# State-space scan with tail sums, mask and skip term off TensorE, and a part of the input projection between its steps

### What does this kernel compute?

```python
z, xBC, dt = split(u @ in_w)              # 384 | 384+32 | 6 heads
dt = softplus(dt + dt_bias)
xc = silu(conv4(xBC) + conv_b)            # causal, 4 taps per channel
xh, Bm, Cm = split(xc)
def step(h, inp):                         # over the tokens, per head
    h = h * exp(dt_t * A) + (dt_t * x_t) B_t
    y = h C_t
y = (ys + D * xh) * silu(z)
out = rmsnorm(y) @ out_w                  # for f and b, joined to 384
ffn = gelu(gelu(joined @ ffn_w1 + b1) @ ffn_w2 + b2)
```

### Which lines change?

- Scan: W gets the tail's sums in its first partition (a scan on VectorE, two transfers, a GpSimd copy per step), and the triangle a row of ones; the mask is multiplied into the product of B and C on VectorE; the skip term is added by VectorE when it empties the bank; GpSimd does the multiplication by silu(z). `span` uses three banks in turn.
- Twelve of the second direction's 56 blocks run between the scan's steps 0 to 3 and 6, through bank 3. ScalarE empties all x blocks and does the first tap of each convolution; B and C are convolved first. dt is turned with two transfers, not twelve.
- The first feed-forward product is done as three fp32r products with leading and rest parts.
- Loads of later weights are issued at other points.

```diff
@@ load queue
-                for h in range(NH):
-                    src = dtp6[32 * d + h:32 * d + h + 1, :].rearrange("p (b n) -> p b n", n=L)
-                    sp.dma_start(dtr[DTC(d, 0, h):DTC(d, 0, h) + NB, :], src).then_inc(S["dt_in"], 16)
+                src = dtp6[32 * d:32 * d + NH, :].rearrange("p (b n) -> p b n", n=L)
+                sp.dma_start(dtr[DTC(d, 0, 0):DTC(d, 0, 0) + NH * NB, :], src).then_inc(S["dt_in"], 16)
+            sp.wait_ge(S["dt_arg"], 3)
+            for d in range(2):
+                sp.dma_start(vrow[d], vtail[d * RD // 2:(d + 1) * RD // 2, :]).then_inc(S["dt_in"], 16)
@@ GpSimd
+            def sums(n):
+                d, b = ITS[n]
+                pool.wait_ge(S["w_made"], 2 * n + 2)
+                pool.tensor_copy(W[0:1, n % 2, :, P:L], vrow[d][:, b:b + NH * NB - NB + 1:NB, :]).then_inc(S["w_made"], 1)
+            def gate(n):
+                d, b = ITS[n]
+                pool.wait_ge(S["yd_ready"], KD * (n + 1))
+                if b == 0:
+                    pool.wait_ge(S["z_evac"], 24 if d else 12)
+                pool.tensor_tensor(CV[:, d * KD:(d + 1) * KD, b * L:(b + 1) * L], w1y[:, n % 2, :, :],
+                                   ZS[:, d * KD:(d + 1) * KD, b * L:(b + 1) * L], ALU.mult).then_inc(S["yz_ready"], 1)
-            for k in range(2 * KD):
-                pool.tensor_scalar(diag[:, k, :], ident, skipd[:, k // KD, k % KD:k % KD + 1], 1.0, ALU.mult, ALU.mult).then_inc(S["x_side"], 1)
-            for n in range(2, len(ITS)):
-                decays(n)
+            for n in range(2, len(ITS) + 2):
+                if n < len(ITS):
+                    decays(n)
+                    sums(n)
                 if n == NB:
                     tails(1)
+                if n >= 3:
+                    gate(n - 3)
+            gate(len(ITS) - 1)
...
+            pool.dma_start(FWH[:, :].rearrange("p (k n) -> p k n", n=HID), i["ffn_w1"].rearrange("(k p) n -> p k n", p=P)).then_inc(S["in_lead"], 16)
...
+                pool.tensor_tensor(FWL[:, k * HID:(k + 1) * HID], ffw1[:, k, :], FWH[:, k * HID:(k + 1) * HID], ALU.subtract)\
+                    .then_inc(S["in_rest"], 1)
@@ ScalarE
             act.wait_ge(S["ld_mamba"], 128)
+            first_tap(0, 3)
+            for m in range(3):
                 for c in range(4):
+                    evac(0, m + 3, c)
+                first_tap(0, m)
+                if m == 0:
+                    nc.scalar.activation(alog[:, :], alog[:, :], ACT.Exp).then_inc(S["dt_act"], 1)
+                    act.wait_ge(S["dt_arg"], 1)
+                    nc.scalar.activation(dte[:, :], dte[:, :], ACT.Exp).then_inc(S["dt_act"], 1)
...
@@ ScalarE, in the scan
+                    if 1 <= n <= 4:
+                        k = 2 * (n - 1) + g
+                        evac(1, 4 + k // 4, k % 4)
+                if n == 0:
+                    first_tap(1, 0)
+                if n in (2, 4):
+                    first_tap(1, n // 2)
                 if n == 6:
                     for m in range(3):
                         silu_x(1, m)
+                        gates(1, 2, m)
+                    gates(1, 2, 3)
@@ TensorE
-                for g in range(2):
-                    mm(o, later[:, :], W[:, p, 3 * g:3 * g + 3, :], start=True, stop=False, skip_group_check=True)
-                    mm(o3, identb[:, :], past_t[:, :].unsqueeze(1).to_broadcast([P, 3, L]), start=False, stop=False, skip_group_check=True)
-                    mm(o3[:, :, P:L], ones[32 * q:32 * q + 32, :], WT[32 * q:32 * q + 32, j:j + 5:2, :], start=False, stop=True, skip_group_check=True)\
-                        .then_inc(S["s_ready"], 1)
+                if j >= 3:
+                    pe.wait_ge(S["e_ready"], j)
+                mm(bank[j % 3][:, 0:3 * L], later[:, :], W[:, n % 2, 3 * g:3 * g + 3, :], start=True, stop=True).then_inc(S["s_ready"], 1)
@@ TensorE, back
-                for m in range(KD):
-                    mm(o[:, m * L:(m + 1) * L], diag[:, d * KD + m, :], CV[:, d * KD + m, b * L:(b + 1) * L],
-                       start=False, stop=False, skip_group_check=True)
@@ TensorE, the scan
             for n in range(len(ITS)):
                 if n + 1 < len(ITS):
-                    span(n + 1)
+                    span(n + 1, 0)
+                    if n < 4:
+                        project(AHEAD + 2 * n)
+                    span(n + 1, 1)
+                    if n == 6:
+                        project(AHEAD + 8)
                     turn_x(n + 1)
...
                 back(n)
+                if n == 6:
+                    project(AHEAD + 11)
@@ TensorE, feed-forward
-                    last = mm(bank[n % 4][:, 0:CH], ffw1[:, k, m * P:(m + 1) * P], BI[:, k, c * CH:(c + 1) * CH],
-                              start=k == 0, stop=k == KD - 1)
+                    mm(bank[n % 4][:, 0:CH], FWH[:, w], BIH[:, x], start=k == 0, stop=False)
+                    mm(bank[n % 4][:, 0:CH], FWH[:, w], BIL[:, x], start=False, stop=False)
+                    last = mm(bank[n % 4][:, 0:CH], FWL[:, w], BIH[:, x], start=False, stop=k == KD - 1)
@@ VectorE
+                v.tensor_tensor(GM, bank[7][:, 0:L], upto_t[:, :], ALU.mult).then_inc(S["gm_ready"], 1)
...
-            def gate(n):
+            def skip(n):
...
+                for m in range(KD):
...
+                    v.scalar_tensor_tensor(out=w1y[:, p, m, :], in0=x, scalar=skipd[:, d, m:m + 1],
+                                           in1=y, op0=ALU.mult, op1=ALU.add).then_inc(S["yd_ready"], 1)
```

More of the change, by code:

```diff
@@ L217, in build @@
         MM = area(creg, 2700, [P, 2, NH, L])
-        dtxr = area(wreg, 4608, [P, 4, DIN])
-        diag = area(XTa, 0, [P, 2 * KD, P])
+        dtxr = [area(mreg, 0, [P, 2, DIN]), area(wreg, 4608, [P, 2, DIN])]
+        w1y = area(areg, 2304, [P, 2, KD, L])
+        step_t = area(areg, 1920, [P, L])
+        GM = area(areg, 1920 + L, [P, L])
+        vtail = area(mreg, 4832, [RD, R])
+        vrow = [area(areg, TP, [1, RD // 2, R]), area(creg, 4392, [1, RD // 2, R])]
         SQ = area(big3, 0, [P, 2 * KD, T])
@@ L399, in build, with in_bank @@
         USES = [(d, c, 6) for d in range(2) for c in range(4)]
-        for d in range(2):
-            USES += [(d, c, m) for m in (3, 4, 5) for c in range(4)] + [(d, c, m) for m in range(3) for c in range(4)]
+        for d, ms in ((0, (3, 4, 5, 0, 1, 2)), (1, (3, 0, 1, 4, 5, 2))):
+            USES += [(d, c, m) for m in ms for c in range(4)]
+        AHEAD = USES.index((1, 0, 4))
         USE = {use: k for k, use in enumerate(USES)}
+        XCS = []
+        for m in (3, 0, 1, 2):
+            XCS += [("evac", 0, m + 3, c) for c in range(4) if m < 3] + [("tap", 0, m)]
+        XCS += [("evac", 1, 3, c) for c in range(4)] + [("silu", 0, m) for m in range(KD)] + [("tap", 1, 0)]
+        for m in (1, 2):
+            XCS += [("evac", 1, m + 3, c) for c in range(4)] + [("tap", 1, m)]
+        XCS += [("silu", 1, m) for m in range(KD)]
+        XC = {name: k + 1 for k, name in enumerate(XCS)}
+        def in_bank(k):
+            return bank[INBANK[k % len(INBANK)] if k < AHEAD else 3]
         def emptied_by(k):
-            d, _c, m = USES[k]
+            d, c, m = USES[k]
             if m == 6:
@@ L410, in emptied_by @@
                 return [(S["z_evac"], sum(u[2] < 3 for u in USES[:k + 1]))]
-            if d:
-                return [(S["xc_ready"], sum(u[2] in (3, 4, 5) and u[0] == 1 for u in USES[:k + 1]))]
-            return [(S["x_evac"], sum(u[2] >= 3 and (u[2] == 6 or u[0] == 0) for u in USES[:k + 1]))]
+            return [(S["xc_ready"], XC["evac", d, m, c])]
         TAIL = slice(L - 32, L)
@@ L674, in _ @@
                 pool.tensor_scalar(outw[:, k, :], outw[:, k, :], normw[:, k:k + 1], 1.0, ALU.mult, ALU.mult).then_inc(S["outw_scaled"], 1)
-            pool.wait_ge(S["bi_dve"], 6)
+            pool.wait_ge(S["y_ready"], 16)
+            pool.dma_start(FWH[:, :].rearrange("p (k n) -> p k n", n=HID), i["ffn_w1"].rearrange("(k p) n -> p k n", p=P)).then_inc(S["in_lead"], 16)
+            pool.wait_ge(S["ld_ffw"], 80)
+            pool.wait_ge(S["in_lead"], 16 * 7)
+            for k in range(KD):
+                pool.tensor_tensor(FWL[:, k * HID:(k + 1) * HID], ffw1[:, k, :], FWH[:, k * HID:(k + 1) * HID], ALU.subtract)\
+                    .then_inc(S["in_rest"], 1)
+            pool.wait_ge(S["bi_dve"], 9)
             pool.memset(SS[:, TT - 1, :], 0.0).then_inc(S["padded"], 1)
@@ L834, in _, with gates @@
                 act.wait_ge(S["inproj"], k + 1)
-                o = bank[INBANK[k % len(INBANK)]][CDT:CDT + NH, 0:2 * L].rearrange("p (b n) -> p b n", n=L)
+                o = in_bank(k)[CDT:CDT + NH, 0:2 * L].rearrange("p (b n) -> p b n", n=L)
                 to = dtp6[32 * d:32 * d + NH, :].rearrange("p (b n) -> p b n", n=L)[:, 2 * c:2 * c + 2, :]
                 nc.scalar.copy(to, o[:, :, ::-1] if d else o).then_inc(S["dt_act"], 1)
+            def gates(d, m, c):
+                k = USE[d, c, m]
```

(181 more changed lines are left out.)

138 lines of the change are left out of this document (61 added, 77 removed).

### What did one profiled run look like?

The page is one execution under the profiler, slowest core; times in us unless marked ns, Lnnn a source line. Parts: engine busy times, 40 slices in busy tenths (PEclk is TensorE's granted clock), DMA queues, the critical chain, the costliest instruction groups (busy, mean ns, idle before and its releaser), DMA issues.

```text
span 870.6 us, 13338 instructions
## 1 busy us (share of the span) xinstructions
PE 692.0 (79%) x4972; PEld 584.1 (67%) x4972; DVE 496.2 (57%) x1253; ACT 332.3 (38%) x735; POOL 248.7 (29%) x257
## 2 busy tenths in 40 slices
PE   3259899998989922844389998779949999999994
PEld 3249656566955821212278887678949999999994
DVE  2287758434210279676157868346615778877761
ACT  0034613233332112552156565405113565666551
POOL 3642432230000000002722323230460144444433
PEclk9769889998889965565599999997969999999998
DMA  8800300001000050006600000100334477777743
GB/s 214 214 1 3 110 1 1 2 1 55 1 1 0 1 140 0 1 0 166 190 4 4 4 4 6 53 21 1 129 89 182 147 228 223 212 215 225 228 115 63
DMA packets 36618, 70.80 MB, mean 81 GB/s; under 512 B 6877, under 2 KB 27576, under 8 KB 34218
## 3 DMA queue, kind: packets, MB, share of 16 engines
q0 software_dynamic: 12128, 45.63, 17.7%
q1 hardware_dynamic: 24426, 24.32, 10.2%
HBM read 59.76 MB, written 10.67 MB: 81 GB/s over the span
## 4 chain that ended last, share of the span: by engine, by line
PE 64%; DVE 16%; DMA 5%; issue 4%; ACT 3%; POOL 3%; SPq 2%; another core or an unknown queue 1%; POOLq 0%; DVEq 0%; ACTq 0%
PE bank L1595 8%; PE bank L1311 4%; PE bank L1194 3%; PE bank L1562 3%; PE bank L1566 3%; PE bank L1565 3%; PE bank L1564 3%; PE bank L1563 3%; PE bank L1284 2%; PE bank L1321 2%; PE bank L1523 2%; PE bank L1237 2%; DVE big L1743 2%; PE bank L1234 2%; DMA v_both_lead<-in_w_v 1%
## 5 line engine op out<-in xcount | busy, mean ns | idle before, releaser
L2112 DVE TENSOR_SCALAR big<-bank 128x256 f32<-128x256 f32 (+1 forms) x126 | 52.1, 414 | 61.3 <-PE bank L1566 37.2
L1094 ACT ACTIVATE big<-bank 128x256 f32<-128x256 f32 (+1 forms) x126 | 47.5, 379 | 64.0 <-PE bank L1566 44.9
L728 POOL TENSOR_TENSOR big<-big,arc 128x423 f32<-128x423 f32 (+1 forms) x48 | 37.8, 815 | 82.0 <-DVE arc L2075 82.0
L761 POOL DMA_INDIRECT total<-big,goal x32 | 54.6, 1705 | 22.7 <-ACT big L1084 13.9
L1562 PE MATMUL bank<-x_lead,w_lead 128*128 128x256 f32 x192 | 56.4, 294 | 0.0
L1565 PE MATMUL bank<-x_both,w_lead 128*128 128x256 f32 x192 | 54.5, 284 | 0.0
L1566 PE MATMUL bank<-x_both,w_rest 128*128 128x256 f32 x192 | 54.2, 282 | 0.0
L1564 PE MATMUL bank<-x_lead,w_rest 128*128 128x256 f32 x192 | 54.1, 282 | 0.0
L1563 PE MATMUL bank<-x_rest,w_lead 128*128 128x256 f32 x192 | 53.9, 281 | 0.0
L2123 DVE SCALAR_TENSOR_TENSOR big<-big 128x256 f32<-128x256 f32 (+1 forms) x126 | 50.1, 410 | 0.1
L2055 DVE TENSOR_REDUCE amx<-bank 128x3 f32<-128x423 f32 (+1 forms) x48 | 25.9, 539 | 41.6 <-PE bank L1433 33.8
(11 more groups left out here) (498 smaller groups left out, 1973.9 us busy)
## 6 DMA issues: line engine op xcount, KB each, us to landing
x_slots<-creg SPq DMA_DIRECT2D x2, 1552.0 KB, 17.8
big<-x_slots SPq DMA_DIRECT2D x16, 194.0 KB
big<-in_patches SPq DMA_DIRECT2D x1, 1536.0 KB, 7.7
areg<-in_e_gate_up SPq DMA_DIRECT2D x1, 1536.0 KB, 24.2
shared_lead<-in_e_gate_up POOLq DMA_DIRECT2D x1, 1536.0 KB, 7.2
wreg<-in_ffn_w SPq DMA_DIRECT2D x1, 1152.0 KB
out<-total SPq DMA_DIRECT2D x2, 423.0 KB
wreg<-in_in_w SPq DMA_DIRECT2D x2, 419.0 KB
```

The source lines that it names most:

```text
L761: pool.indirect_dma_start(out=total, in_=YS[:, j % 2, q * D:(q + 1) * D], in_offset=None, out_offset=bass.IndirectOffsetOnAxis(ap=goal[:, ...
L1094: nc.scalar.activation(GS[:, n % 3, 0:w], bank[2 * (n % 2)][:, 0:w], ACT.Silu).then_inc(S["g_silu"], 1)
L2112: v.tensor_scalar(UM[:, n % 3, 0:w], bank[2 * (n % 2) + 1][:, 0:w], 10.0, -10.0, ALU.min, ALU.max).then_inc(S["u_clip"], 1)
```

### What were the times without the change?

| | |
|---|---|
| time, median of 3 runs | 874.67 us (873.03 to 881.44) |
| the profiled execution | 872.51 us, its span 870.6 us |
| busy share of the span | PE 79%, DVE 57%, ACT 38%, POOL 29% |
| first product of the input projection | at 59.88 us |
| first direction's convolutions on VectorE | 81.18 to 104.4 us |
| `back` of the first step; end of the last | 118.88; 209.9 us |
| first feed-forward product | 247.20 to 283.2 us |
| granted TensorE clock, 100 to 125 us; 125 to 210 us | 0.73; 1.00 |

### What was expected?

The prediction took the kernel to be bounded first by VectorE's convolutions, then by TensorE in the scan. An earlier start of 15 us, 16 us in the scan and 5 us at the feed-forward gave 36 us: about 838 us, range 820 to 856.

### What happened to the run time?

The edit saved 3.6% of the run time.

The changed kernel takes 844.38 us (median of ten runs, 842.68 to 846.64) against 875.45 us: ratio 0.9635, 95% interval 0.9603 to 0.9668, 31 us less. The profiled execution took 840.61 us, its span is 838.3 us, 32.3 us under the span of before. Lines from here on are those of the changed kernel, unless a row is said to be of another.

What follows compares the result with a forecast made beforehand.

Steps and rivals of the forecast that it cites:

- a scan that starts 15 us earlier: Ahead of the scan: VectorE's convolutions end near 91 us, not 104; ScalarE, more laden, sets the start, estimated 15 us earlier.
- a scan 16 us shorter: Scan: 31 us from shorter TensorE steps, less 8 for blocks, 5 for step 6 and 2 at the end; about 16 us.
- 5 us at the feed-forward product: First feed-forward product: 36 us becomes 162 products, 28 us; splitting the input costs 3 us; gain 5 us.
- ScalarE would set the start: Ahead of the scan: ScalarE, more laden, sets the start once VectorE's convolutions finish near 91 us, not 104.
- The 6 us for two transfers in place of twelve: Ahead of the scan: two issues for dt instead of twelve small transfers would save some 6 us.
- TensorE's step fall from 6.01 to 4.05 us: Scan: each step loses skip, mask and tail-sum products, 1.96 us, leaving 4.05 us; sixteen steps give 31 us.
- 8 for twelve blocks of the input projection: Scan: twelve blocks moved between the steps, five products of 0.13 us each, take back 8 us.
- 5 for step 6: Scan, step 6: ScalarE's three Silus, four gates and table changes, and TensorE's wait for a bank, cost 5 us.
- 2 at the end: End of the scan: the skip term and GpSimd's gate cost 2 us.
- The step that failed: Scan: VectorE's work, perhaps 2.7 us a step, and GpSimd's, some 2.8, fit under TensorE's 4.05 us.
- The 3 us for the split of its input: First feed-forward product: splitting its input into two parts costs 3 us.
- The other side: Scan: new waits pull TensorE to the lower clock, 8.1 us a step, 33 us lost, about 885 us; slower chance 0.03.

### Why was the prediction right, and which of its terms were off?

The forecast was 838 us, 36 us less than before, from a scan that starts 15 us earlier, a scan 16 us shorter and 5 us at the feed-forward product. Measured were 31 us: by the traces 17.2, 10.8 (12.0 less 1.2 in the norm behind it), and 3.4.

The main cause of the 31 us is work taken off the two engines that set the time one after the other: off VectorE ahead of the scan, off TensorE in it. With some 9 us of evacuations and taps put back on VectorE the kernel took 8.3 us more; and the kernel before, with nothing but the mask, tail-sum and skip products left out, took 840.8 us for 873.48 (one execution; three others, at a lower clock, took 862 to 887 us).

*The start.* The forecast put it on VectorE, which would lose twelve evacuations and a quarter of the taps, and have B and C done early; then ScalarE would set the start. VectorE's convolutions end at 90.0 us for 104.4, and the start is 17.2 us earlier. That ScalarE then sets it was wrong: with the evacuations and first taps put back from ScalarE to VectorE the kernel took 852.68 us, 8.3 us more, though ScalarE had less to do; with B and C convolved last it took 849.52 us, 5.1 us more. In the trace the last wait ahead of the scan is for GpSimd's copies, 1.1 us; what less work on GpSimd would bring was not tried. The 6 us for two transfers in place of twelve hold for dt itself: from the first issue to its use it took 9.3 us before and 3.6 us where B and C were convolved last, so that VectorE was free for it. In the changed kernel dt is taken up 4.5 us sooner, right behind the taps of B and C, which now fill the wait. What the transfers alone bring to the kernel's time was not tried.

*The scan.* The forecast had TensorE's step fall from 6.01 to 4.05 us, 31 us in all, less 8 for twelve blocks of the input projection (56 in all, 28 a direction), 5 for step 6, 2 at the end. The removal was sized too small: undisturbed steps take 3.70 us, and the kernel before with just these products left out had the same 3.70 us with TensorE busy throughout. The 1.96 us of the products taken away are there; besides, the four decay products, now with nothing between them, take 1.53 us for 1.82, and the turn of x 0.41 for 0.48. (Fourteen steps are whole; the last two were some 2.25 us long before.)

The step that failed is the next one, that VectorE's 2.7 us and GpSimd's 2.8 us a step fit under TensorE's. As sums of rows taken alone the two sizes are right, 2.8 us each. The forecast left out the nine taps of the second direction that VectorE does in steps 0 to 6, and took VectorE and GpSimd to run beside each other for free. A tap takes 1.99 us in the mean there for 1.40 alone, and `mix`, 1.03 us before the change, 1.04 to 3.41 us. In steps 2 to 4 VectorE is busy throughout (5.37 of 5.40 us), TensorE waits, and then its clock falls to 0.52. With the nine taps left out the clock stayed at 1.00 there, the scan took 70.5 us for 79.1, and the kernel 835.21 us, 9.2 us less (6.6 by its ratio to the kernel before). So the taps, with the clock that falls behind them, took some 7 to 9 us of the scan's gain. Of the 8.5 us that steps 2 to 5 lose to them (27.4 us for 18.9), TensorE's own waits are only 2.1 us; the rest is TensorE busy for longer at the lower clock. That it is the waits that bring the clock down is inferred: the fall follows them here, and without the taps both are gone.

The 5 us allowed for step 6 were too many: without the taps 4.4 us remain around it, TensorE waits 1.6 us of them for ScalarE, and the kernel before had a step 2.45 us longer than the others at the same place. One late wait is missing from the forecast: two additions for the norm, 4.2 us on VectorE from 169.45 us on, make that step 5.82 us long instead of 3.70.

*The feed-forward product.* 28 us were forecast for its 162 products, 30.3 us measured, in part since its first microseconds run at the low clock (products 0.31 us apart at 223 us, 0.17 us at 250). The 3 us for the split of its input were 2.9. With plain fp32 put back the kernel took 847.3 us, 2.9 us more, within the noise; that run's trace shows 1.0 us. So a gain of 1 to 4 us is likely, and not proved.

That 31 us came so near 36 is in part luck: the 7 to 9 us that the taps took were offset, by some 7 us, by a start 2.2 us better than forecast and by 0.35 us more off each of fourteen steps (an estimate from the numbers above).

*The other side.* The forecast's way to a slower kernel was TensorE at the low clock for the whole scan, 8.1 us a step, 885 us. (Its own terms, 33 us lost there and 20 us won elsewhere, give 888 us, and more with the blocks.) It did not come in the changed kernel, but it is near: with only the four blocks of step 6 put ahead of the scan, three of four executions took 860 to 864 us, while the fourth took 836.4. The trace of one of the three has TensorE at the low clock from step 6 to the scan's end, 6.88 us a step; why the clock did not come back stays open.

### What carries over to other kernels?

When work leaves the engine that sets a stage, list everything that the next engine does in each step, single ones too, and take its durations from rows in which its neighbours are busy: here a tap of 1.40 us became 1.99 beside GpSimd. A wait of TensorE can cost more than its length when the clock falls behind it: here 2.1 us of waits went with 8.5 us of longer steps. Work that a less laden engine can take ahead of a stage is worth nearly its full time as long as the engine it leaves sets the start: putting some 9 us of evacuations and first taps back on VectorE cost 8.3 us.

### What did the runs show of the hardware?

VectorE and GpSimd slow each other when VectorE has two operands in SBUF. The multiplication of `mix` with one operand in PSUM took 1.03 or 1.04 us in each of the kernel before's sixteen steps, also where 0.7 us of it lay beside GpSimd's product. With both in SBUF it took 1.04 us alone and 1.24 to 3.41 us beside GpSimd. Which of the two pays differs. GpSimd's product took 2.70 us beside VectorE's taps, but its usual 1.60 us here, inside a `mix` of 2.86 us (timelines of VectorE and of GpSimd, changed kernel):

```profile
155.07 2.86 DVE L1905 TENSOR_TENSOR creg<-wreg,areg 128x846 f32<-128x846 f32 x1
```

```profile
155.43 1.60 POOL L667 TENSOR_TENSOR areg<-mreg,areg 128x846 f32<-128x846 f32 x1
```

The Trainium skill, "SBUF — State Buffer", section "Who interferes with whom", says that a VectorE instruction with two SBUF inputs contends with a GpSimd instruction that reads SBUF; the trace agrees, 1.04 us alone against 2.86 us here.

A GpSimd copy of 78 numbers in one partition took 0.24 us at the shortest (4 of 16) but 0.94 to 1.23 us in the other steps.

TensorE stayed at the lower of its levels, 1.2 of 2.4 GHz (granted clock 0.50), for 50 us in which it was busy throughout. The Trainium skill, "TensorE: Matmul & The Clock Gate", section "What's actually happening", says that activity releases the throttle; that run did not agree, although the same fp32 products of the scan ran at the full clock in other executions.
